# First loop of a fused decoder: the second row split and the attention-flow mix run one step later on VectorE

### What does this kernel compute?

```python
q = (x @ Wq).reshape(B, N, H, Dh)
k = (x @ Wk).reshape(B, N, H, Dh)
v = (x @ Wv).reshape(B, N, H, Dh)
scores = jnp.einsum('bqhd,bkhd->bhqk', q, k) * Dh ** (-0.5)
attn = jax.nn.softmax(scores, axis=-1)
std_out = jnp.einsum('bhqk,bkhd->bqhd', attn, v).reshape(B, N, D)
...
flow = jnp.einsum('bns,bsd->bnd', infl, dec)
flow = flow * jax.nn.sigmoid(x @ Wg + bg)
out = (STD_RATIO * std_out + SPLAT_RATIO * flow) @ Wo
```

### Which lines change?

The second row split (`max_rows1`) and the mix (`mixed`, line 991) of VectorE move from offsets 8 and 24 to 9 and 25. Both old offsets are the first of the element's eight steps, both new ones the second. The PSUM bank that the mix reads is planned to be held 2.6 steps instead of 1.6. Nothing else is changed; TensorE's own stages (`turn_rows1` at 10, `mix` at 23, `project_out` at 27) stay.

```diff
@@ -434,7 +434,7 @@
         stages = [
-            (16, "flow"), (3, "max_rows0"), (8, "max_rows1"), (16, "read_flow"), (24, "mixed"), (27, "project_out"), (16, "fold_cross"), (31, "cross_out"), (22, "normalise"),
+            (16, "flow"), (3, "max_rows0"), (9, "max_rows1"), (16, "read_flow"), (25, "mixed"), (27, "project_out"), (16, "fold_cross"), (31, "cross_out"), (22, "normalise"),
@@ -600,7 +600,7 @@
             def mix(u):
                 pe.wait_ge(*on_ready.at(NT * (u + 1)))
-                ps = ring.open(pe, "on", u, held=1.6)
+                ps = ring.open(pe, "on", u, held=2.6)
```

### What does the profiler show before the change?

How to read it: one execution, slowest core, us unless ns; L and a number is a source line. 1 busy time by engine, 2 the same in 40 slices (tenths; PEclk the granted TensorE clock), 3 DMA queues, 4 the chain that set the end, 5 groups by cost and what they waited for, 6 DMA issues and landing times. The chain is left out here.

```text
span 1863.8 us, 43667 instructions
## 1 busy us (share of the span) xinstructions
PE 1640.1 (88%) x15584; PEld 1267.8 (68%) x15584; DVE 1323.7 (71%) x4587; ACT 1140.5 (61%) x2772; POOL 1044.9 (56%) x1598
## 2 busy tenths in 40 slices
PE   7999899997999999999999999999878999499920
PEld 4566666666877777777777777776656777389920
DVE  6788888755678888888888888997647885601127
ACT  2566666553788887777787877777314775144412
POOL 4477777653345665656666666666431433175275
PEclk8999999999999999999999999999879999699975
DMA  4111111102000000000000000000023320355222
GB/s 101 50 50 55 56 55 56 52 8 83 19 1 2 1 7 6 4 7 9 7 9 7 9 4 5 5 5 6 7 59 101 98 85 16 105 76 78 57 65 85
DMA packets 80222, 70.23 MB, mean 38 GB/s; under 512 B 16000, under 2 KB 67082, under 8 KB 79882
## 3 DMA queue, kind: packets, MB, share of 16 engines
q1 hardware_dynamic: 74730, 56.33, 10.0%
q0 software_dynamic: 4608, 9.45, 3.6%
q10 hardware_dynamic: 672, 1.67, 0.3%
HBM read 26.52 MB, written 13.63 MB: 22 GB/s over the span
## 5 line engine op out<-in xcount | busy, mean ns | idle before, releaser
L2293 POOL TENSOR_SCALAR probs<-probs,rsums 128x128 f32<-128x128 f32 (+1 forms) x512 | 208.7, 426 | 295.1 <-DVE rsums L2190 294.3
L1056 POOL TENSOR_SCALAR at_least<-magnitudes,candidates 128x512 bf16<-128x512 f32 x128 | 198.7, 1567 | 99.1 <-DVE candidates L941 99.1
L1911 ACT ACTIVATE probs<-probs,low 128x130 f32<-128x130 f32 (+1 forms) x512 | 227.7, 461 | 6.3 <-DVE low L2174 6.2
L2174 DVE CUSTOM_DVE_ANT_0 probs<-dist,pq,nmin 128x128 f32<-128x128 f32 (+1 forms) x512 | 181.4, 410 | 68.4 <-PE pq L1627 68.2
L1013 DVE TENSOR_REDUCE negmax<-ps_scores 128x4 f32<-128x1024 f32 x128 | 156.2, 1220 | 53.5 <-PE ps_scores L632 52.4
L810 ACT ACTIVATE pT<-ps_scoresT 128x1024 f32<-128x1024 f32 x128 | 131.1, 1024 | 79.7 <-PE ps_scoresT L640 75.7
L2184 DVE COPY pT<-pq 128x384 f32<-128x384 f32 x256 | 130.3, 551 | 3.9 <-PE pq L1642 3.9
L1822 ACT ACTIVATE qn<-pq 128x512 f32<-128x512 f32 x128 | 77.2, 603 | 72.2 <-PE pq L1484 70.5
L3315 POOL DMA_INDIRECT m_x<-token_rows,m_idx_put x80 | 75.7, 947 | 79.5 <-DVE m_idx_put L3245 33.2
L1627 PE MATMUL pq<-k1T,q1T 64*128 64x128 f32 (+1 forms) x1024 | 119.3, 351 | 0.5 <-ACT k1T L1837 0.4
L3267 DVE COPY m_y<-pm 128x256 f32<-128x256 f32 x40 | 17.0, 425 | 139.4 <-PE pm L3153 139.4
(11 more groups left out here) (546 smaller groups left out, 5100.2 us busy)
## 6 DMA issues: line engine op xcount, KB each, us to landing
qkT<-qk_parts SPq DMA_DIRECT2D x48, 256.0 KB, 2.6
cqT<-cq_parts SPq DMA_DIRECT2D x24, 256.0 KB, 2.5
expert_answers<-m_y SPq DMA_DIRECT2D x40, 128.0 KB, 1.9
m_w<-in_L_ffn_moe_w_dram SPq DMA_DIRECT2D x16, 256.0 KB, 5.8
ckT<-ck_parts SPq DMA_DIRECT2D x24, 128.0 KB, 2.6
x<-in_x_dram SPq DMA_DIRECT2D x16, 128.0 KB, 2.2
qkT<-no_max_rows SPq DMA_DIRECT2D x16, 128.0 KB, 2.5
x_mid<-x SPq DMA_DIRECT2D x16, 128.0 KB, 1.8
```

What stands on the lines that cost most here:

```text
L1056: pool.tensor_scalar(at_least[:, a, :], mags[:, 512 * (a // 2):512 * (a // 2) + 512], cf[:, a:a + 1], None, ALU.is_ge).then_inc(mask_ready ...
L1911: ins = act.activation(probs[:, a, keys_nulls(i, w)], probs[:, a, keys_nulls(i, w)], ACT.Exp, bias=low[:, a, i:i + 1], scale=-1.0, accum_o ...
L2174: ins = dve.tensor_tensor_reduce(probs[:, a + t, keys(i, w)], dist[:, (1 - t) * P:N], ps[:, t * P:t * P + w], slopes[h], nmin[u][:, t, h:h ...
L2293: ins = pool.tensor_scalar(probs[:, a + t, keys(i, w)], probs[:, a + t, keys(i, w)], rsums[:, a + t, i:i + 1], 1.0, ALU.mult, ALU.mult)
```

### What were the times without the change?

| | |
|---|---|
| median of 3 runs | 1866.3 us (1865.6 to 1869.03) |
| the profiled execution: its own time | 1865.61 us |
| the profiled execution: its span | 1863.8 us |
| PE busy | 1640.1 us (88%) |
| DVE busy | 1323.7 us (71%) |
| ACT busy | 1140.5 us (61%) |
| POOL busy | 1044.9 us (56%) |
| between 200 and 300 us: PE, DVE, ACT, POOL busy | 89.52, 81.04, 61.15, 72.91 us |
| between 200 and 300 us: granted TensorE clock | 0.98 |

### What did the forecast say?

The prediction took TensorE, waiting mostly for VectorE's row maxima in the first loop, as the bound. Odd elements 5 us, even ones 2, fill and drain 1 to 2, less about 1, gave 1859.3 us, range 1854.5 to 1864.5.

### What happened to the run time?

New time over old: 1.0223, so slower.

The changed kernel takes 1911.67 us (median of 9 runs, 1894.11 to 1914.98) against 1867.66 us before (median of 10). The ratio is 1.0223, with a 95% interval of 1.0197 to 1.0248: 44 us slower, where 1859.3 us was forecast. Of the 19 executions of the kernel before that stand beside the last two experiments, one took 2383 us at a mean granted clock of 0.635; it is left out. In the profiled executions the span grew from 1863.8 to 1912.8 us. All of that lies in the first loop: its last turned scores ran at 428.0 us before and at 477.0 us after, and the 1436 us behind them are the same length in both.

The account below looks back on a forecast made before the run.

Parts of the forecast that it names:

- What bounds the kernel: First loop, 35 to 400 us: TensorE busy about nine tenths, waiting mostly for VectorE's row maxima, 10.8 and 8.2 us.
- the reduction in question: VectorE's maxima reduction after an element's first step, starting at 238.63 us: to start about 1 us earlier, ending 0.91 and 0.68 us waits.
- Some 8 us of 1866.3 us go, less about 1 us for other waits that become the last one: First loop sum: odd elements 5 us, even ones 2 us, fill and drain steps 1 to 2 us, less about 1 us.
- one sentence on how the time could end on the other side: Ring of four shared banks: mix bank taken longer, choices reordered, 0.5 us per element over 16, 1873 us; slower had chance 0.07.
- The moved work fits ahead of the next reduction, which had 0.62 us of idle time, and only a tenth or two of each gain is given back: VectorE, ahead of the next maxima reduction: about 1.0 us of split and mix lands there, a tenth or two lost later.

Follow-up runs that it names:

- the last two experiments: Against the kernel before: only the row split one step later, 1866.42 us; only the mix one step later, its bank planned for 3.2 steps, 1857.89 us.

### Why was the prediction wrong?

**The main cause.** TensorE takes the PSUM bank that holds the transposed attention before VectorE's mix, now one step later, has read it. Over the first loop it waits 2.6 to 2.7 us for it in seven odd elements and up to 1.0 us in six even ones, 23.8 us in all, and after 11 of these 13 stops its granted clock is 0.50 for some 3 to 10 us. With the same moves and only the planned holding time of that bank raised from 2.6 to 3.2 steps, these waits vanish and the kernel takes 1875.3 us, 9 us above the kernel before, and not 1911.7 us, 44 us above it. With the waits left in place and TensorE kept busy by filler products through them, it takes 1882.5 us, 17 us above: the half clock is about 27 us of the loss.

**What bounds the kernel (right).** The prediction said that in the first loop TensorE waits mostly for VectorE's row maxima, and that the split and the mix stand ahead of one late reduction. The changed kernel does wait less for the maxima: 4.5 us with the scores and 6.4 us with the filler products over the loop, where it was 10.8 and 8.2 us. And the reduction in question does start about as much earlier as was said: 0.9 us behind its scores instead of 1.7 us.

**"Some 8 us of 1866.3 us go, less about 1 us for other waits that become the last one" (the step that failed).** This sum took the bank out of the reckoning and left it to one sentence on how the time could end on the other side. There the mechanism was named rightly (the mix bank stays taken longer and the plan chooses otherwise) but priced at 0.5 us in each of 16 elements, for a time of 1873 us (8 us on top of 1866.3 us are 1874.3 us). The runs showed 2.6 and 1.0 us, in 13 elements, 23.8 us instead of the 1 us of the sum. The price could have been read: after the move the mix comes behind a maxima reduction of 1.2 us and a split, while TensorE wants the attention product's bank ahead of the end of that reduction (in the changed kernel at 263.5 us, when the reduction ends at 264.5 us and the mix at 265.9 us); and the planned ends of the mix bank (23 + 2.6) and the flow bank (24 + 1.6) are both 25.6, which leaves the choice to the order of the banks. The longer planned time was also not the cost: alone it takes 1867.1 us, against 1865.9 us for the kernel before, and without it the moves take 1928.3 us (two executions).

**The clock (missing from the prediction).** Every wait was priced at its own length. All waits of the first loop together rose by 18 us (35.7 to 53.6 us), and the span by 49 us. The rest is TensorE at 1.2 GHz: for the same instructions it was busy 31 us longer, the granted clock between 200 and 300 us fell from 0.98 to 0.90, and the attention product behind the wait took 1.81 us and not 1.07 us. The profile of the kernel before gave a sign of it: that kernel already places filler products in this loop, and its clock there was 0.97 to 1.00 in each hundred microseconds, with stretches of 0.50 from 216 to 219 us and from 387 to 393 us.

**The moved work fits ahead of the next reduction, which had 0.62 us of idle time, and only a tenth or two of each gain is given back (mis-sized).** The moved work was put at about 1.0 us, its time at the old place. At the new place it takes 1.6 us, since the split runs beside GpSimd's masks there, its copies taking 0.45 us where they took 0.24, and its subtractions 0.68 us where they took 0.24. The mix keeps its 0.41 us. With the bank wait cured, TensorE waits 0.93 us for the next maxima in even elements, after another wait of 0.58 us, and in the stretch behind it the clock is 0.50: 1875.3 us, 0.5% above the kernel before [1.0035, 1.0068]. The two pieces hurt only together: with only the split moved the kernel takes 1866.4 us (ratio 0.9993), with only the mix moved and its bank planned for 3.2 steps it takes 1857.9 us (ratio 0.9953 [0.9938, 0.9968]). That is close to the 1859.3 us forecast for both, but by another change, and how much of it the 3.2-step plan brings was not measured.

### What carries over to other kernels?

When an instruction that reads a shared buffer is moved later, look first at who opens that buffer next, and at which of its instructions: a release that slips behind a long instruction costs the other engine far more than the mover's own duration. Where buffers are given out by a plan, list the planned ends for ties and set them by when the reader is really through, not by the number of steps it was moved. Price an idle time of TensorE with the granted clock of the stretch behind it; where stretches of half clock follow the stops, keeping TensorE busy through them can pay though nothing waits less: here it gave back about 27 us, with 23.8 us of stops.

### What did the runs show of the hardware?

- The length of a stop does not settle whether the clock falls. In the changed kernel TensorE stops seven times for 2.6 to 2.7 us. Behind five of these stops the granted clock is 0.50 for a while, as from 267 to 276 us behind the one that ends at 266.1 us, though TensorE is busy without a break from 270 us on; behind the two that end at 212.8 and 322.0 us it stays at 1.00. With both moves and the bank planned for 3.2 steps, two stops of 0.58 and 0.93 us with 1.9 us between them are followed by half clock. The kernel before had stops of 0.91 and 0.87 us as near to each other, with filler products behind the second, and kept 1.00 there, but behind a single stop of 0.68 us that ends at 214.2 us it fell to 0.50 from 216 to 219 us. What decides between these cases is not shown.
- Executions of the changed kernel differ by 21 us, where those of the kernel before, in the same comparison, differ by 6.5 us (1865.4 to 1871.9). The time goes with the mean clock of the whole execution: the fastest took 1894.11 us at 0.945, the slowest 1914.98 us at 0.928.
- VectorE's instructions on 128 x 8 elements slow down beside GpSimd's masks. In the changed kernel the longest single copy of the split took 0.44 us and the longest subtraction 0.60 us, where the slowest before took 0.29 and 0.17 us. The Trainium skill says so of the subtraction in "SBUF — State Buffer", section "Who interferes with whom": a VectorE instruction with both inputs in SBUF contends with a GpSimd instruction that reads SBUF. The trace agrees: the subtraction has both inputs there and slows most, and the mix, which reads one input from PSUM, keeps its 0.41 us. The copies, with one input, slow too. The page "SBUF — State Buffer" of the Trainium skill, section "Summary: rules for kernel authors", also says that the later of the two is blocked until the other is through. Four masks run there for 6.19 us without a break, about 1.55 us each, and the subtraction never lost more than 0.44 us. The measurement decides: the block here was shorter than a whole GpSimd instruction.
